# Local attention: shifted halves of the values copied by GpSimd instead of ScalarE

### What does this kernel compute?

```python
# B, N, D = 16, 512, 128; HEADS 8, DIM_HEAD 64, WINDOW 64, DEPTH 2
def local_attention(q, k, v):
    w = n // WINDOW
    bq = q.reshape(b, h, w, WINDOW, d) * QK_SCALE
    bk = k.reshape(b, h, w, WINDOW, d)
    bv = v.reshape(b, h, w, WINDOW, d)
    def look_around(t):                      # the window before, then this one
        p = jnp.pad(t, ((0, 0), (0, 0), (1, 0), (0, 0), (0, 0)))
        return jnp.concatenate([p[:, :, :w], p[:, :, 1:]], axis=3)
    bk, bv = (look_around(bk), look_around(bv))
    sim = jnp.einsum('bhwid,bhwjd->bhwij', bq, bk)
    sim = jnp.where(mask, -jnp.finfo(sim.dtype).max, sim)
    attn = jax.nn.softmax(sim, axis=-1)
    return jnp.einsum('bhwij,bhwjd->bhwid', attn, bv)

def _layer(x, ...):
    q, k, v = jnp.split(shift_token(x) @ wqkv, 3, axis=-1)
    q, k = rotary_xpos(l2norm(q) * qs, l2norm(k) * ksc)
    x = x + local_attention(q, k, v) @ wo
    ...                                      # then a gated feed-forward part
```

### Which lines change?

ScalarE no longer fills `vw`. GpSimd copies the halves from `vt` into `vw`, one chunk later, between its inverse norms and its work on the next input. TensorE waits for `vw` ahead of the first product with the values instead of ahead of the transposes into the shared bank. The new waits on GpSimd are there to order the copies against each other and against the readers of `vw` and `vt`.

```diff
@@ tensor, step_a
                 if one:
                     pe.wait_ge(sm_done, did(at - 1))
                     pe.wait_ge(v_ev, did(at - 1))
-                    pe.wait_ge(vw_done, windows_moved(l, *chunk_of(i, c, 1)))
                     transposes(MIX, lambda b: ra[:, 0, b * P:(b + 1) * P], [(b, b) for b in range(4)]).then_inc(tq_mm, 1)
...
                 if two:
                     pe.wait_ge(pt_ev, half_did(at - 2, 0))
                     pe.wait_ge(on_done, did(at - 3))
+                    pe.wait_ge(vw_done, did(at - 2))
                     values(0, (c - 2) % C)
@@ scalar, step_a
-                if one:
-                    c1 = (c - 1) % C
-                    act.wait_ge(v_mm, did(at - 1))
-                    if c1 < C - 1:
-                        act.copy(vw[0:L_WIN, c1 + 1, :], bank[L_WIN:P, MIX, :]).then_inc(vw_done, 1)
+                c1 = (c - 1) % C
...
                 if now:
                     act.wait_ge(v_mm, did(at))
-                    act.copy(vw[L_WIN:P, c, :], bank[0:L_WIN, MIX, :])
                     act.copy(vt[:, c, :], bank[:, MIX, :]).then_inc(v_ev, 1)
@@ gpsimd, step_a
                     pool.tensor_tensor(rs[:, c1, 0:L_HEADS], ss[:, 0:L_HEADS], mhalf[:, 0:L_HEADS], ALU.pow).then_inc(rs_done, 1)
+                    pool.wait_ge(v_ev, did(at - 1))
+                    apart(pool, g)
+                    pool.wait_ge(pv_mm, did(at - 4))
+                    apart(pool, g)
+                    pool.wait_ge(rs_done, did(at - 1))
+                    apart(pool, g)
+                    if c1 < C - 1:
+                        pool.tensor_copy(vw[0:L_WIN, c1 + 1, :], vt[L_WIN:P, c1, :]).then_inc(vwu_done, 1)
+                        pool.wait_ge(vwu_done, windows_moved(l, *chunk_of(i, c, 1)))
+                        apart(pool, g)
+                    pool.tensor_copy(vw[L_WIN:P, c1, :], vt[0:L_WIN, c1, :]).then_inc(vw_done, 1)
+                    pool.wait_ge(vw_done, did(at - 1))
+                    apart(pool, g)
                 if chunk_range(i, c, -1):
                     if c == C - 1:
                         pool.wait_ge(ys_done, sbase + i + (2 + START))
                     shift_in((c + 1) % C, at + 1)
```

More of the change, by code:

```diff
@@ L665, in l1_local @@
     vw_done = sem("vw_done")
+    vwu_done = sem("vwu_done")
     ss_done = sem("ss_done")
@@ L905, in _ @@
     def _(act):
-        for x in (sqq_done, sqk_done, tq_ev, tk_ev, v_ev, vw_done, elo_done, ehi_done, ot_ev, hn_done):
+        for x in (sqq_done, sqk_done, tq_ev, tk_ev, v_ev, elo_done, ehi_done, ot_ev, hn_done):
             act.sem_inc(x, START)
@@ L1139, in _ @@
     def _(pool):
-        for x in (rs_done, rsk_done, qn_done, hs_hi_done, hs_done):
+        for x in (rs_done, rsk_done, qn_done, hs_hi_done, hs_done, vw_done, vwu_done):
             pool.sem_inc(x, START)
```

### Where does the old version spend its time?

The page is one execution under the profiler, slowest core; times in us unless marked ns, Lnnn a source line. Parts: engine busy times, 40 slices in busy tenths (PEclk is TensorE's granted clock), DMA queues, the critical chain, the costliest instruction groups (busy, mean ns, idle before and its releaser), DMA issues. The chain is left out here.

```text
span 3916.2 us, 94480 instructions
## 1 busy us (share of the span) xinstructions
PE 3563.2 (91%) x25840; PEld 2440.1 (62%) x25841; DVE 3222.2 (82%) x10948; ACT 3013.2 (77%) x6299; POOL 1838.5 (47%) x2060
## 2 busy tenths in 40 slices
PE   7999769589999999999999976999998899999987
PEld 5777658445555555555555655777775567777655
DVE  6888556579898989898989966888886788888776
ACT  2333434589999999999999966999995399999934
POOL 2222347635454545454545555555551155555412
PEclk9999879789999999999999998999999999999998
DMA  1000121200000000000000000000000000000001
GB/s 32 10 11 11 47 68 51 71 12 3 7 3 6 3 6 3 6 8 1 8 1 6 0 1 25 0 0 0 0 0 12 6 1 0 0 0 0 0 0 43
DMA packets 58049, 45.11 MB, mean 12 GB/s; under 512 B 7390, under 2 KB 51491, under 8 KB 57763
## 3 DMA queue, kind: packets, MB, share of 16 engines
q1 hardware_dynamic: 53282, 34.06, 2.9%
q0 software_dynamic: 4608, 9.45, 0.9%
HBM read 30.38 MB, written 13.11 MB: 11 GB/s over the span
## 5 line engine op out<-in xcount | busy, mean ns | idle before, releaser
L270 PE MATMUL bank<-a_hid,a_w_f 128*128 128x512 f32 x1024 | 524.8, 595 | 0.0
L923 ACT ACTIVATE l_pb<-l_sm,l_nmx,l_rs 128x128 f32<-128x128 f32 x1024 | 495.9, 499 | 0.0
L380 ACT ACTIVATE a_hid<-bank,a_cols 128x512 f32<-128x512 f32 x512 | 347.2, 687 | 75.2 <-PE bank L46 74.1
L416 DVE TENSOR_SCALAR a_xn<-bank,a_mv,a_rstd 128x128 f32<-128x128 f32 x1024 | 347.8, 402 | 15.1 <-POOL a_rstd L500 5.9
L44 PE MATMUL bank<-a_x_lo,a_w_f_hi 128*128 128x512 f32 x512 | 343.6, 671 | 17.1 <-DVE a_x_lo L424 14.4
L500 POOL TENSOR_TENSOR a_rstd<-a_ve,a_mhalf 128x4 f32<-128x4 f32 x256 | 321.1, 1254 | 21.3
L498 POOL TENSOR_SCALAR a_ve<-a_mv 128x4 f32<-128x4 f32 x256 | 72.0, 281 | 445.6 <-DVE a_mv L75 445.6
L1025 DVE CUSTOM_DVE_ANT_0 l_sm<-bank,l_band 128x128 f32<-128x128 f32 x1024 | 234.0, 286 | 22.0 <-PE bank L796 21.2
L511 POOL TENSOR_TENSOR a_y<-a_ffo,xw_all 128x512 f32<-128x512 f32 x128 | 186.7, 1459 | 133.8 <-ACT a_ffo L386 133.4
L515 POOL TENSOR_TENSOR a_y<-a_att,xw_all 128x512 f32<-128x512 f32 x128 | 165.2, 1290 | 179.2 <-ACT a_att L398 179.2
L70 DVE BATCH_NORM_STATS2 a_st<-bank 128x6 f32<-128x128 f32 x1024 | 227.1, 284 | 22.1 <-PE bank L255 15.5
(11 more groups left out here) (303 smaller groups left out, 11328.2 us busy)
## 6 DMA issues: line engine op xcount, KB each, us to landing
l_xt<-in_L_attn_hidden_states SPq DMA_DIRECT2D x64, 64.0 KB, 1.8
x_tok<-xw_all SPq DMA_DIRECT2D x16, 256.0 KB, 2.3
gn_y<-y_tok SPq DMA_DIRECT2D x16, 256.0 KB, 2.8
a_w_f<-in_L_attn_Wf SPq DMA_DIRECT2D x16, 256.0 KB, 2.8
out_x<-n_xn SPq DMA_DIRECT2D x16, 256.0 KB, 2.3
ex_w<-in_L_ffn_W SPq DMA_DIRECT2D x8, 256.0 KB, 4.6
l_w_qkv<-in_L_ffn_wqkv SPq DMA_DIRECT2D x2, 768.0 KB, 4.4
ex_xin<-x_tok,src_all POOLq DMA_INDIRECT x72, 2.6
```

What stands on the lines that cost most here:

```text
L270: return pe.matmul(bank[:, F, :], w_f2[:, f, :], hid[:, f, :], start=(f == 0), stop=(f == FT - 1))
L380: act.activation(hid[:, f, :], bank[:, H + f % 2, :], ACT.Gelu_apprx_tanh, bias=col_f1(b, f)).then_inc(h_done, 1)
L416: last = dve.tensor_scalar(dst[:, c, :], tiles(src)[:, c, :], mv[:, i, c, 0:1], rstd[:, i, c:c + 1], ALU.subtract, ALU.mult)
L923: a = act.activation(pb[:, c % 2, h, :], sm[:, h, :], ACT.Exp, bias=nmx[:, h:h + 1], scale=rs[:, cc, h:h + 1], accum_out=psum[:, c % 2, h: ...
```

### How fast was the old version?

| | before |
|---|---|
| time, median of 3 runs | 3917.7 us (3917.24 to 3920.04) |
| time of the profiled execution | 3917.97 us |
| its span | 3916.2 us |
| TensorE busy | 3563.2 us (91%) |
| VectorE busy | 3222.2 us (82%) |
| ScalarE busy | 3013.2 us (77%) |
| GpSimd busy | 1838.5 us (47%) |

### What happened to the run time?

The kernel now needs 1.7% less time.

| | before | after |
|---|---|---|
| time, median of 4 runs each | 3918.76 us (3917.24 to 3920.04) | 3850.06 us (3848.39 to 3853.39) |
| ratio | | 0.9827, 95% interval 0.9815 to 0.984 |
| span of the profiled execution | 3916.2 us | 3848.0 us |
| TensorE busy | 3563.2 us (91%) | 3526.3 us (92%) |
| VectorE busy | 3222.2 us (82%) | 3224.2 us (84%) |

The kernel became 68.7 us faster (1.7%). ScalarE lost 126 us of work and GpSimd got 145 us; VectorE's work did not change.

What follows compares the result with a forecast made beforehand. ScalarE was taken to bound the local stage at about 9.1 us a chunk, with VectorE binding next at 8.2; some 8.5 us a chunk saves 0.55 us x 128 = 70 us, giving 3848 us, range 3808 to 3900.

Steps and rivals of the forecast that it cites:

- ScalarE sets the pace: Local stage: ScalarE busy 98.24 of 100 us; the change takes 130 us of copies off it, 1.02 us a chunk.
- Only about half of that becomes time saved: Local stage: 0.55 us saved a chunk of the 1.02 us removed, times 128 chunks, 70 us.
- in-order hand-offs: Local stage: hand-offs between engines all near 8.2 us a chunk were expected to make some 8.5 us a chunk.
- What VectorE can do alone limits the gain: Local stage: VectorE binds as well once ScalarE is relieved, its busy share being 8.2 us a chunk.
- Without the copies ScalarE would come to 8.1 us a chunk: Local stage: the full 1.02 us of removed copies would bring ScalarE from about 9.1 to 8.1 us a chunk.
- The wait of the transposes for the second copy: Shared bank: TensorE's transposes wait for ScalarE's second copy, 5.1 us in 200; the copies stood in that chain.
- GpSimd takes the copies at 0.61 us each into idle time: GpSimd: copies of 0.610 us, about 1.4 us a chunk with semaphore waits, fill its 3.2 us wait for squared sums.
- The next chunk's input comes later: GpSimd's input work after the copies: ready 1.4 us later, still over a microsecond before TensorE wants it.
- The other side: GpSimd copies much dearer than 0.61 us or slowing VectorE: GpSimd's chain sets 9.4 us a chunk, 3955 us; slower: 0.08.

### Why was the prediction right, and which of its steps were off?

The main cause of the measured outcome: ScalarE was late with the squares, and VectorE, which comes second in work, stood idle for them; with two copies a chunk taken off ScalarE this idle time is gone. It was 23.6 us in a stretch of 400 us, 0.53 us a chunk of 9.06 us, and the chunk became shorter by 0.53 us, 68 us in the 128 chunks of the local stage; the whole kernel became 68.7 us faster (3918.8 to 3850.1 us). With ScalarE doing the copies again, out of SBUF (the on-chip memory in which `vt` and `vw` lie) and without the transposes waiting for them, the kernel took 3957.8 us and VectorE waited 42.2 us in 400 for the squares. With only the smaller part of the copies moved (56 us of ScalarE's work) ScalarE stayed as busy as before, 98% of the stretch, and the kernel became 54 us faster, nearly all of what was taken off.

- *ScalarE sets the pace (98% busy) and is relieved of 130 us, 1.02 us a chunk.* Right. Its busy time fell by 126.4 us, and in the stage from 8.91 to 7.93 us a chunk, by 0.97 us.
- *Only about half of that becomes time saved, since VectorE's own work is 8.2 us a chunk; 8.5 us a chunk, 3848 us.* Right in the sum: 8.53 us and 3850.06 us. VectorE's work is 8.10 us a chunk in both kernels. The reason given for the remaining 0.3 us, in-order hand-offs, was not worked out from any row, so that the sum came within 2 us is in part luck: 0.1 us a chunk more or less would have moved it by 13 us. VectorE's idle time a chunk was 0.96 us before, of which the wait for the squares was 0.53, and 0.42 us after. Of these 0.42 us, the three named waits that are left are 0.23 us at most (4.5, 4.3 and 1.8 us in 400); the rest are gaps too small for a row. Taking the named wait off the old chunk, 9.06 - 0.53, gives 8.53 us directly, with no estimate of hand-offs. This is no exact rule: with either part of the copies moved alone the wait fell by 0.36 us a chunk and the chunk by 0.41 and 0.45 us.
- *What VectorE can do alone limits the gain.* Only in part. With VectorE's sum of squares cut by 0.53 us a chunk on top of the change, the time fell by 16 us and not by 68; VectorE then waited 0.48 us a chunk for the scores. So a second limit lies 0.12 us a chunk below the first. The trace of that run points to TensorE: its matmuls waited for other engines for only 3.8 us in 400 (10.0 us in the changed kernel, 6.3 of them for VectorE's rotated queries and keys), and they were busy for 395.75 us, in which their latency is counted. No run tests whether less work for TensorE would lower this limit. The same cut of VectorE's work without the change gave 13 us, about 10 of which, by the rows, are a wait of ScalarE, once a sequence, for the product of the keys.
- *Without the copies ScalarE would come to 8.1 us a chunk.* Its work did, but not its step: of the 0.97 us by which its busy time fell, 0.53 us is time saved and 0.44 us is new idle time of ScalarE (0.15 us a chunk before, 0.59 after). Most of it is one wait: the copies had stood between the last exponential and a copy that needs TensorE's transposes of it, and had covered that round trip. Without them ScalarE waits 17.9 us in 400 there, 0.38 us a chunk. The prediction did not see this wait. That it cost nothing in the end, since VectorE's own work came first, is argued and not shown by a run. The parts do not add up: moving the first copy alone gave 52 us, the second alone 54 us, both 69 us. Either part alone takes VectorE's wait for the squares from 23.6 to about 8 us in 400, and the other finds only that rest.
- *The wait of the transposes for the second copy (5.1 us in 200) also goes.* It went, but it is not what brought the gain. With it gone and ScalarE's load kept, the kernel was 40 us slower than before, and with the transposes still behind the second copy and only the first copy moved, it was 52 us faster. The trace of before sets a bound too: ScalarE was idle for 0.15 us a chunk, so with its load kept a bank that comes free earlier could save at most 20 us of the 69.
- *GpSimd takes the copies at 0.61 us each into idle time of 3.2 us a chunk.* Right. They took 0.608 us. With the copies left out altogether the kernel took 3848.5 us, the same as with them within the spread of the runs. The added time was put at 1.4 us a chunk and is 1.6: 1.06 us of copies and 0.58 us of waits on its own semaphores (27.3 us in 400), where the estimate had about 0.3. GpSimd was busy 6.4 us a chunk, 7.0 with those waits; 6.7 were expected. GpSimd's wait for the squared sums went from 3.1 to 0.9 us a chunk, so about that much room is left.
- *The next chunk's input comes later, but over a microsecond before it is wanted.* Right: 1.1 us before TensorE's product in the chunk looked at.
- *The other side: the copies dearer than 0.61 us, or VectorE slowed by them.* Neither came. VectorE's additions with two inputs in SBUF kept a mean of 1.225 us, its reduction one of 1.209 us, its rotations one of 0.68 us.

On the last point the Trainium skill (GPSIMD Engine Reference, "Specifications") says that GpSimd shares its interfaces to SBUF with VectorE, and that they contend while VectorE runs an instruction with two inputs in SBUF or in a mode that uses two ports. In this kernel it is not seen on VectorE's side: the mean of these additions is 1225 ns in both kernels. In the chunk looked at, the new copies run from 2701.60 to 2702.98 us, and VectorE's additions start at 2697.24 and 2705.43 us, so a true meeting was not put to the test there. Of elementwise work the Trainium skill (GPSIMD Engine Reference, "Engine selection") says that with one input GpSimd is "roughly line-rate". Here GpSimd's 64x512 copy took 0.61 us and VectorE's 64x512 copy of the shifted tokens 0.42 us, so GpSimd needed 1.45 times as long: taken as VectorE's rate, the sentence does not fit this copy, and the measurement decides.

### What carries over to other kernels?

When work is taken off the busiest engine, look at what the second engine waits for: here the total of its waits for the relieved engine, 0.53 us a chunk, was the gain, out of 1.02 us of copies removed, and it could be read from the trace of before. One kernel shows this, so take it as an estimate. Look also at what the removed work was covering: these copies stood in a round trip between two engines, and taking both away left a wait of 0.38 us a chunk in their place. Work that goes to a third engine was free here because that engine's wait at the same place, 3.1 us a chunk, was longer than the 1.6 us of the work with its semaphore waits.

### What did the runs show of the hardware that was not expected?

- With the copies back on ScalarE and read from SBUF, one of 64x512 took 0.617 us, against 0.58 us out of the PSUM bank in the kernel before, and the next instruction started 0.65 us after it. In the same trace the copies of 128x512 out of PSUM into `pt`, `kT` and `oT` start only 0.46 to 0.48 us apart, though each lasts 0.57 to 0.61 us: they overlap. In the kernel before, a copy into 64 partitions started 0.59 to 0.61 us after the one ahead of it, and the one behind it as much later.
- GpSimd moved 64 partitions to the other 64 in the same 0.61 us that it needs for 128 partitions in place.
- Waiting on a semaphore for its own earlier instruction left GpSimd idle for 0.16 to 0.27 us in the chunk looked at, and for 0.4 us at the longest.
